# Gated cross-attention block with a top-1 expert layer on one core: the orders of calls on all four engines ahead of the third expert laid anew

**Profile.** One profiled execution on the slowest core, in us unless ns is written; L12 is line 12 of the kernel. 1 busy time (PEld: TensorE's weight loads), 2 busy tenths in 40 slices (PEclk: granted clock), 3 DMA queues, 4 the chain that ended last, 5 costly groups with the idle time before them and its releaser, 6 DMA issues.

```text
span 108.0 us, 2201 instructions
## 1 busy us (share of the span) xinstructions
PE 95.5 (88%) x740; PEld 81.3 (75%) x740; DVE 84.5 (78%) x243; ACT 72.0 (67%) x158; POOL 58.2 (54%) x102
## 2 busy tenths in 40 slices
PE   0986897989949999899999999999999999999940
PEld 0333666778626788789789998999989999899930
DVE  1499999999787499999889189999968669397510
ACT  5015899999979996945950658997848748496000
POOL 6064759877796899974877401442704307052141
PEclk9999999999999999999999999999999999999999
DMA  1999399999917414310488999997999200001011
GB/s 16 310 336 293 135 388 304 375 380 386 351 46 249 146 53 141 133 61 9 118 344 237 383 351 414 341 419 279 387 373 333 97 0 15 33 0 55 0 49 49
DMA packets 14602, 22.66 MB, mean 210 GB/s; under 512 B 1287, under 2 KB 13063, under 8 KB 13568
## 3 DMA queue, kind: packets, MB, share of 16 engines
q1 hardware_dynamic: 13824, 20.46, 53.2%
q0 software_dynamic: 768, 2.07, 5.7%
HBM read 20.46 MB, written 2.10 MB: 209 GB/s over the span
## 4 chain that ended last, share of the span: by engine, by line
PE 52%; DVE 30%; issue 5%; ACT 4%; DMA 3%; POOL 2%; POOLq 1%; DVEq 0%
PE bk L1425 23%; PE bk L1436 12%; PE bk L1438 6%; DVE am L805 4%; DMA x<-in_x 3%; DVE x L886 3%; DVE st L729 3%; DVE am L752 2%; DVE am L758 2%; PE bk L1372 2%; PE bk L1244 2%; PE bk L1409 2%; PE bk L1320 2%; DVE wide_a L826 1%; DVE prio L901 1%
## 5 line engine op out<-in xcount | busy, mean ns | idle before, releaser
L498 POOL DMA_INDIRECT out<-xrow,sidx x8 | 13.6, 1705 | 31.3 <-DVE xrow L1050 29.8
L1425 PE MATMUL bk<-rows_w,w_sb 128*128 128x128 f32 x192 | 23.0, 276 | 0.0
L1425 PEld LDWEIGHTS bk<-rows_w,w_sb 128*128 128x128 f32 x192 | 22.2, 192 | 0.3
L1436 PE MATMUL bk<-w2p,hh 128*128 128x512 f32 x56 | 20.8, 409 | 0.2 <-DVE hl L1038 0.2
L1038 DVE TENSOR_TENSOR hl<-bk,hh 128x512 fp32r<-128x512 f32 x16 | 10.8, 687 | 6.3 <-ACT hh L611 6.3
L1438 PE MATMUL bk<-w2p,hl 128*128 128x256 f32 x56 | 15.7, 281 | 0.0
L590 ACT ACTIVATE w2p<-w_sb 128x1024 fp32r<-128x1024 f32 x12 | 12.1, 1050 | 5.0 <-PE bk L1438 5.0
L1031 DVE TENSOR_TENSOR w2p<-w_sb,w2p 128x1024 fp32r<-128x1024 f32 x12 | 14.2, 1220 | 0.4
L1244 PE MATMUL bk<-identb,upper 128*128 128x512 bf16 x40 | 11.4, 419 | 2.6 <-POOL upper L311 2.6
L1436 PEld LDWEIGHTS bk<-w2p,hh 128*128 128x128 f32 x56 | 10.6, 189 | 2.9 <-issue 0.7
L604 ACT ACTIVATE bk<-bk 128x512 f32<-128x512 f32 x16 | 9.4, 585 | 2.8 <-PE bk L1425 2.7
(11 more groups left out here) (177 smaller groups left out, 227.9 us busy)
## 6 DMA issues: line engine op xcount, KB each, us to landing
w_sb<-in_w SPq DMA_DIRECT2D x12, 1024.0 KB, 6.5
x<-in_x SPq DMA_DIRECT2D x4, 256.0 KB, 3.6
cw<-in_ctx_gu SPq DMA_DIRECT2D x4, 256.0 KB, 4.1
cw<-in_w SPq DMA_DIRECT2D x1, 1024.0 KB, 5.2
out<-x SPq DMA_DIRECT2D x4, 256.0 KB, 2.5
x<-in_w SPq DMA_DIRECT2D x1, 1024.0 KB, 4.7
wide_a<-in_w SPq DMA_DIRECT2D x1, 1024.0 KB, 5.0
wide_b<-in_w SPq DMA_DIRECT2D x1, 1024.0 KB, 8.6
```

Source lines behind the costliest of these rows:

```text
L498: nc.gpsimd.indirect_dma_start(out_rows, bass.IndirectOffsetOnAxis(ap=sidx[:, e:e + 1], axis=0), yo[:, e % 2, :], None, bounds_check=last_ ...
L1425: ins = nc.tensor.matmul(HB[e % 2][:, m, n * C:(n + 1) * C], wv[:, k, f:f + P], xgT[:, e % B, k], start=(k == 0), stop=(k == K - 1))
L1436: nc.tensor.matmul(YB[e % 2], hh[:, e % 2, n], w2p[:, e % 2, n].rearrange("p a d -> p (a d)"), start=(n == 0), stop=False)
```

**Timings so far.**

- three timed runs: 109.66, 110.89, 111.19 us; median 110.89
- profiled execution: 109.87 us, of which the span from first to last instruction is 108.0 us
- busy over the span: PE 95.5 us (88%), DVE 84.5 (78%), ACT 72.0 (67%), POOL 58.2 (54%)
- chain that ended last: PE 52%, DVE 30%, issue 5%, ACT 4%, DMA 3%, POOL 2%

**Computes.**

```python
def smooth_quant_linear(x, w):                 # both sides scaled per column, then rounded per row
    s  = sqrt(max(amax_col(x), EPS) / max(amax_col(w), EPS)); s = max(s, EPS)
    xs, ws = x / s, w * s
    x_scale = max(amax_row(xs), EPS) / 127;  w_scale = max(amax_row(ws), EPS) / 127
    return round(xs / x_scale) @ round(ws / w_scale).T * x_scale * w_scale.T
def expert_forward(xe, guw, dw):
    gate, up = split(smooth_quant_linear(xe, guw))
    return smooth_quant_linear(silu(gate) * up, dw)
x = x + tanh(g_xattn) * vmap(expert_forward)(layernorm(x), fside, ctx)      # 4 sequences
x = x + tanh(g_ffn) * moe(layernorm(x), w_gate, w1, w2)
# moe: softmax of 8 logits, top 1, at most 128 tokens of 1024 per expert in order of arrival;
# h = gelu(tokens @ w1[e]) (256 -> 1024), out = h @ w2[e] (1024 -> 256), times the gate, added back
```

**Modification.** The lists of calls of POOL, ACT, DVE and PE are put in another order up to the third expert. No function changes, no call is added or taken away, and the loops over the later experts and SP's list stay. The diff, with its indentation cut:

```diff
--- before.py
+++ after.py
@@ -432,31 +432,32 @@
 root1(0)
 root1(1)
 root1(2)
-gate_w(0)
 rstd1(3)
 shift1(3)
 norm1(3)
+gate_w(0)
+round1(0, 1)
+gate_w(1)
 round1(0, 0)
-gate_w(1)
-round1(0, 1)
-round1(1, 1)
 root1(3)
 round1(1, 0)
+more_consts()
+gate_w(2)
+round1(1, 1)
+round1(2, 1)
 round1(2, 0)
-row_part(0)
-gate_w(2)
+act_product(0)
 gate_w(3)
-round1(2, 1)
-act_product(0)
 round1(3, 1)
 root2(0)
 round1(3, 0)
 act_product(1)
+act_product(2)
+root2(1)
+root2(2)
+row_part(0)
 row_part(1)
-root2(1)
-act_product(2)
 act_product(3)
-root2(2)
 round2(0)
 root2(3)
 round2(1)
@@ -464,11 +465,10 @@
 scales_out(1)
 row_part(2)
 row_part(3)
+scales_out(2)
 round2(2)
-more_consts()
+scales_out(3)
 round2(3)
-scales_out(2)
-scales_out(3)
 rstd2(0)
 norm2(0, 0)
 norm2(0, 1)
@@ -628,66 +628,66 @@
 norm1(2)
 scale1(0, 1)
 scale1(0, 0)
+scale1(1, 0)
 scale1(1, 1)
-scale1(1, 0)
+scale1(2, 1)
+quantise1(0, 1)
 scale1(2, 0)
-scale1(2, 1)
 quantise1(0, 0)
-quantise1(0, 1)
+quantise1(1, 0)
 quantise1(1, 1)
-quantise1(1, 0)
-quantise1(2, 0)
 move_row1(0)
 move1(0)
 scale1(3, 1)
 scale1(3, 0)
 quantise1(2, 1)
+quantise1(2, 0)
+move_row1(1)
 silu(0)
+quantise1(3, 1)
 move1(1)
-quantise1(3, 1)
-move_row1(1)
+move1(2)
 quantise1(3, 0)
-move1(2)
+move_row1(2)
 silu(1)
-move_row1(2)
+silu(2)
 scale2(0)
 move1(3)
-silu(2)
-tanh_gates()
 move_row1(3)
+scale2(1)
 silu(3)
-scale2(1)
 quantise2(0)
 scale2(2)
+tanh_gates()
 quantise2(1)
 scale2(3)
 move2(0)
+move2(1)
 quantise2(2)
-move2(1)
 quantise2(3)
 square2(0)
 move2(2)
 square2(1)
 move2(3)
+split_high(0, 0)
 square2(2)
 square2(3)
-split_high(0, 0)
+first_turned()
 split_high(0, 1)
-first_turned()
 half_logits()
 gelu_table()
 gelu(0, 0)
 hidden_high(0, 0)
 gelu(0, 1)
 hidden_high(0, 1)
+turned(1)
 split_high(1, 0)
-turned(1)
 turned(2)
+split_high(1, 1)
 gelu(1, 0)
+hidden_high(1, 0)
 gelu(1, 1)
-hidden_high(1, 0)
 hidden_high(1, 1)
-split_high(1, 1)
 turned(3)
 for e in range(2, E):
     split_high(e, 0)
@@ -1073,114 +1073,115 @@
 bn(2)
 guard_w(0)
 aggr(2)
+amax_x(0)
 recip_w(0)
 var(2)
-amax_x(0)
-amax_w(1)
 floor_w(0)
 product_w(0)
+amax_w(1)
+ratio1(0)
 guard_w(1)
-ratio1(0)
+amax_w(2)
 recip_w(1)
 amax_x(1)
 floor_w(1)
+guard_w(2)
 product_w(1)
-amax_w(2)
+recip_w(2)
 ratio1(1)
-guard_w(2)
+bn(3)
 amax_x(2)
-recip_w(2)
-centre_w()
 floor_w(2)
 product_w(2)
 ratio1(2)
-bn(3)
+aggr(3)
+centre_w()
 amax2(0, 1)
-aggr(3)
+var(3)
+amax2(0, 0)
 guard2(0, 1)
-amax2(0, 0)
-var(3)
 guard2(0, 0)
-amax2(1, 1)
+recip2(0, 1)
+mean_eps(2)
+amax2(1, 0)
 recip2(0, 0)
 amax_w(3)
-recip2(0, 1)
-guard2(1, 1)
-amax2(1, 0)
-recip2(1, 1)
-amax2(2, 0)
 guard2(1, 0)
 guard_w(3)
-guard2(2, 0)
+amax2(1, 1)
 recip2(1, 0)
 recip_w(3)
-recip2(2, 0)
+guard2(1, 1)
 amax_x(3)
+recip2(1, 1)
+product_w(3)
 floor_w(3)
-product_w(3)
 ratio1(3)
 amax2(2, 1)
+mean_eps(1)
 damax()
+amax2(2, 0)
+guard2(2, 1)
+recip2(2, 1)
+guard2(2, 0)
+recip2(2, 0)
 dguard()
-guard2(2, 1)
-gate_up(0, 1)
-recip2(2, 1)
+gate_up(0, 0)
 drecip()
-gate_up(0, 0)
 amax2(3, 1)
-mean_eps(1)
 guard2(3, 1)
 recip2(3, 1)
+gate_up(0, 1)
 amax2(3, 0)
+guard2(3, 0)
 dfloor()
-guard2(3, 0)
+mean_eps(0)
 recip2(3, 0)
 amax3(0)
-mean_eps(3)
 ratio2(0)
 gate_up(1, 0)
 gate_up(1, 1)
-mean_eps(2)
 gate_up(2, 0)
+gate_up(2, 1)
 amax3(1)
-gate_up(2, 1)
 ratio2(1)
+amax3(2)
+ratio2(2)
 amax4(0)
 gate_up(3, 0)
-gate_up(3, 1)
 guard4(0)
 recip4(0)
-amax3(2)
-ratio2(2)
-amax3(3)
-mean_eps(0)
+gate_up(3, 1)
 amax4(1)
 guard4(1)
 recip4(1)
+amax3(3)
 ratio2(3)
 amax4(2)
 guard4(2)
 recip4(2)
 amax4(3)
+mean_eps(3)
 guard4(3)
 recip4(3)
 add_x(0)
+add_x(1)
 lmax_(0)
-add_x(1)
+lmax_(1)
 prio_(0)
-lmax_(1)
+prio_(1)
 pmax_(0)
+pmax_(1)
 onehot_(0)
-prio_(1)
-pmax_(1)
+onehot_(1)
 token(0)
-onehot_(1)
+token(1)
 loc_(0)
+hotc_(0)
+loc_(1)
 hot0_(0)
-hotc_(0)
-token(1)
+hot0_(1)
 add_x(2)
-hot0_(1)
 lmax_(2)
 add_x(3)
 prio_(2)
@@ -1192,35 +1193,34 @@
 onehot_(3)
 norm2(2, 1)
 hot0_(2)
+hot0_(3)
 norm2(3, 1)
 loc_(3)
 loc_(2)
 token(2)
-hot0_(3)
-loc_(1)
+token(3)
 hotc_(1)
-token(3)
 hotc_(2)
 hotc_(3)
 first_turned()
 gather_index()
 scatter_index()
 relative_logits()
+split_low(0, 0)
 ovr()
-split_low(0, 0)
 split_low(0, 1)
 hidden_low(0, 0)
 slot_scales()
 hidden_low(0, 1)
 expert_in(1)
+expert_in(2)
 softmax()
-expert_in(2)
 expert_in(3)
+hidden_low(1, 0)
 split_low(1, 0)
-hidden_low(1, 0)
-hidden_low(1, 1)
 split_low(1, 1)
 slot_gates_out()
+hidden_low(1, 1)
 expert_add(0)
 for e in range(2, E):
     if e > 2:
@@ -1465,50 +1465,50 @@
 fill(3, 0, 8)
 turn_x(0)
 turn_x(1)
+mean_w()
 fill(3, 0, 3)
 fill(3, 0, 2)
 turn_x(2)
-mean_w()
-fill(3, 0, 2)
 turn2(0, 1)
 turn2(0, 0)
+turn2(1, 0)
+fill(3, 0, 2)
 fill(3, 0, 4)
 turn2(1, 1)
-turn2(1, 0)
-turn2(2, 0)
 turn2(2, 1)
 turn_x(3)
 rows1(0)
 turn3(0)
+turn2(2, 0)
 rows1(1)
 product1(0)
 turn2(3, 1)
-turn3(1)
 turn2(3, 0)
 rows1(2)
+turn3(1)
+turn3(2)
 product1(1)
-turn3(2)
+product1(2)
 rows1(3)
-product1(2)
 turn3(3)
 turn4(0)
 product1(3)
 fill(0, 1, 3)
 turn4(1)
 fill(1, 1, 6)
-turn4(2)
 turn5(0)
 fill(2, 1, 3)
+turn4(2)
+turn5(1)
 turn4(3)
-turn5(1)
 product2(0)
 product2(1)
 turn5(2)
 fill(3, 1, 1)
 turn5(3)
 positions(0)
+positions(1)
 product2(2)
-positions(1)
 product2(3)
 sort(0)
 sort(1)
```

**Effect.** The kernel now needs 1.0% less time.

| | kernel before | changed kernel |
|---|---|---|
| runs, median | 109.49 to 111.19 us, 110.28 | 108.42 to 109.27 us, 108.75 |
| profiled execution, and its span | 109.87, 108.0 us | 108.64, 106.8 us |

The ratio of the runs is 0.990, with a 95% interval of 0.985 to 0.994: about 1% faster, and clearly off 1. By the bound of 2% it is "the same", as was forecast; 109.3 us was forecast, 0.55 us more than was measured. The two profiled spans differ by 1.2 us, and the forecast had 1.1; the medians differ by 1.5. Ratios, and the ranges of runs given for the experiments, leave out executions over 1.5% longer than the fastest of the same kernel.

A forecast was written before the change was run, and what follows sets the result against it. Bound: the experts' solid PE block, whose start hangs on the front half. Terms 0 - 0.65 - 0.2 - 0.15 to 0.25 + 0 = -1.1 us, from 110.4 to 109.3 us; range 107.9 to 111.1 us.

The forecast's parts named there:

- Step 1: Up to 11.5 us: var(2) later, ratio1(0) earlier, first scale still at 11.46 us; worth 0.
- Step 2: Statistics and root of sequence 3: 1.1 us earlier, but hidden by ACT's full queue; taken at nothing.
- Steps 3 to 5: ACT and DVE around silu(3): silu(2) and scale2(1) earlier, silu(3) unchanged, quantise2(0) 0.65 us earlier at 30.8.
- Step 6: From second quantisation to the residual: gain grows from 0.65 to 0.85 us, with more_consts moved early on POOL.
- Step 7: Routing, sequences 0 and 1 interleaved: gain grows from 0.85 to 1.0, then 1.1 us at hidden(0, 0).
- Step 8: Second expert, hidden_low(1, 1) behind both split_low(1): costs 0, with 0 to 0.4 us of cover.
- DVE's small steps and POOL's roundings: Small DVE steps wait for POOL's roundings, about 1.3 us over four; taken at nothing, other end all on the path.
- A: Rival, slower: gate_up(3, 0) waits for a late act_product(2), sum about +0.4 us, 110.8 us; chance 0.16.
- B: Rival, no change: stalls of 0.65 us at act_product(2) leave 0.45 us of gain, 110.0 us; chance 0.20.
- C: Rival, more: remaining ACT and some DVE idle time also goes, -2.3 us, 108.1 us; chance 0.14.
- D: Rival: experts wait for weights, so nothing is gained, 110.4 us; chance 0.02.

The follow-up runs named there:

- front_only: Kernel before with the new order only up to ratio2(0) on DVE, round1(3, 0) on POOL, quantise1(3, 0) on ACT, turn3(3) on PE; ratio 0.9965.
- routing_only: Kernel before with the new order only from add_x(0) to index(3), more_consts landing ahead of round2(2); ratio 0.999 to the kernel before.
- front_noconst: front_only with more_consts left behind round2(2), as in the kernel before; ratio 0.996 to the kernel before.
- consts_late: Changed kernel with more_consts back in its old place ahead of round2(3); ratio 0.998 to the kernel before.
- knot_only: Kernel before with the new order only from where front_only's part ends to recip4(3), row_part(3), quantise2(3), turn5(3); more_consts ahead of act_product(1); ratio 1.0085.
- knot_clean: knot_only with more_consts left behind round2(2), as in the kernel before; ratio 1.013 to the kernel before.
- pairs_old: Changed kernel with turn4(2) ahead of turn5(0), turn4(3) ahead of turn5(1), quantise2(2) ahead of move2(1), as before; ratio 0.987 to the kernel before.
- consts_only: Kernel before with only more_consts moved, to behind round1(1, 0) on POOL; ratio 0.998 to the kernel before.
- no_expert_part: Changed kernel with the old order behind the routing, in the first two experts; ratio 0.984 to the kernel before.
- fewer_fills: Changed kernel with 9 instead of 14 filler matmuls at the start of PE's list; ratio 0.989 to the kernel before.
- pairs_fills: Changed kernel with the old order of pairs_old and 11 instead of 14 fillers at the start; ratio 0.987 to the kernel before.

**Why the prediction was right, step by step.**

- **The bound** (experts as a solid block, so the start of hidden(0, 0) is all): right. From hidden(0, 0) to the end it is 58.75 us against 58.77, and 1.18 us at hidden(0, 0) became 1.2 us of span.
- **Step 1** (0 up to the first scale): 11.46 was forecast, 11.65 measured. turn_x(0) came at 8.04 instead of 7.12 us, behind slower fillers (last section), and the order has a share. It puts var(2) behind amax_x(0), which waits for turn_x(0). So rstd1(2) on POOL waits longer for var(2), and shift1(2) and root1(0) stand behind it. POOL of the kernel before, then of the changed kernel:

```profile
8.89 0.69 POOL L335 TENSOR_TENSOR rs<-ve,mhalf 128x2 f32<-128x2 f32 x1 [1.32 <-DVE ve L742]
```

```profile
9.65 0.69 POOL L335 TENSOR_TENSOR rs<-ve,mhalf 128x2 f32<-128x2 f32 x1 [2.11 <-DVE ve L742]
```

  From the start of amax_x(0) to the first scale it takes 2.72 to 2.74 us in the five kernels with the old front, and 2.93 to 2.98 in the nine with the new one. Where turn_x(0) is early this is made good, since amax_x(0) itself then comes earlier (8.43 us in front_only, 8.72 before; first scale 11.37 and 11.46). Where it is late it is not: with turn_x(0) at 8.57 to 8.59, the first scale is at 11.96 in routing_only, which has the old front, and at 12.17 and 12.19 in front_noconst and consts_late, which have the new one. The walk had var(2) late, but with turn_x(0) on time. No run moved var(2) by itself.
- **Step 2** (the front is worth nothing, hidden by ACT's queue): **wrong as a statement on the part**, though most times in it were about right (root1(3) came at 19.17 for 18.7). From the first scale ACT ran ahead of the old order: silu(1) at 26.48 - 11.65 = 14.83 against 15.20 before. Alone the front is worth about 0.3 us, and without it the knot has no gain to give. I had priced each part in the one order that has all of them, and then read the terms as if each were its own.
- **Steps 3 to 5** (silu(2), scale2(1), the pivot on DVE): right. silu(3) at 30.37 for 30.4, scale2(1) at 29.40 for 29.4, gate_up(3, 0) at 29.86 for 29.9, quantise2(0) at 30.70 for 30.8. The gain at quantise2(0) is 0.75 us in span time and 0.94 from the first scale, where the sum had 0.65: this term was too small. front_only and front_noconst have 0.21 and 0.20 us at this place, so most of what was missing can be the front's own share. The pivot was shown by knot_only and knot_clean.
- **Step 6** (to the residual): add_x(0) at 37.04 for about 37.05. That turn5(0) ahead of turn4(2) costs turn4(2) time is shown by DVE's 1.86 us, and that this was slack here by pairs_old. In knot_clean the same pair went with quantise2(2) 0.93 us late. more_consts was mentioned with the right mechanism, but it carried no figure of its own in the sum; undone in the new order (consts_late) it costs 0.75 us of the 1.37, while done in the old order (consts_only) it gives 0.34.
- **Step 7** (routing): right in place. add_x(2) at 41.62 for 41.45, hot0_(2) at 45.02 for 45.0 to 45.05, sorts at 45.49 for 45.45, hidden(0, 0) at 48.05 for 48.1. The routing order gives 0.5 us on top of front and knot; the sum had 0.15 and 0.1 for it. What it gives alone was not measured cleanly.
- **Step 8** (second expert): right, with a little more cover than feared. DVE and PE of the changed kernel, the answers to the earlier trace rows:

```profile
60.67 0.69 DVE L1038 TENSOR_TENSOR hl<-bk,hh 128x512 fp32r<-128x512 f32 x1 [3.06 <-ACT hh L611]
61.27 2.35 DVE L1031 TENSOR_TENSOR w2p<-w_sb,w2p 128x1024 fp32r<-128x1024 f32 x2
...
64.02 0.69 DVE L1038 TENSOR_TENSOR hl<-bk,hh 128x512 fp32r<-128x512 f32 x1
```

```profile
65.28 0.40 PE L1436 MATMUL bk<-w2p,hh 128*128 128x512 f32 x1
```

  hidden_low(1, 1) ends at 64.71, expert_out(1, 1) starts at 65.28: 0.57 us of cover where 0 to 0.4 was worked out. no_expert_part agrees, by what comes behind hidden(0, 0).
- **The number**: in part luck. Behind the first scale the gain was 1.37 us and not 1.1, and 0.19 us of it went at the start, where the sum had 0; so the spans differ by 1.2. The median came out 0.55 us below the forecast, because the medians differ by 1.5 us where the sum had 1.1, and because before's came to 110.28 where 110.4 was taken.
- **DVE's small steps and POOL's roundings.** In the old order four of them took 0.38 to 0.54 us; in the new one the same kinds in that part take at most 0.27, the one at 24.60 with 0.26 among them. So the stalls went away with the order, but little of their 1.3 us was on the path: front_noconst, which loses them too, is 0.26 us shorter. Value zero was nearer than the other end. What the Trainium skill says on the page "SBUF — State Buffer", section "Who interferes with whom" (the second of the two is blocked until the first is done) fits those rows; no run here tried the lock by itself, so that it is the cause stays argued. All four of the old steps end 0.02 us after one of POOL's roundings. "A small DVE step" was too wide, though: a RECIPROCAL at 18.43 us, inside POOL's rounding that starts at 18.33, took 0.15 us; the four are all TENSOR_SCALAR.
- **The rivals.** A's mechanism exists: a late act_product(2) made quantise2(0) late in knot_only. Its condition (act_product(2) ending after 29.7) was not met, with 28.52. B would have needed stalls at the pivot, and ratio2(2) was on time. C was held off by silu(3), which stayed at its place; by the median, though, 108.75 us lies about midway between the forecast's 109.3 and C's 108.1. D: no gap in the expert block.

**What to carry to other kernels.**

The parts of a reordering don't add: here one gained 0.3 us alone, one lost 0.5 to 0.9 alone, and together they gained 0.9. So undo a part from the new order as well as trying it alone before you say what it is worth, and look at where shared work lands in such a hybrid. When a list is rearranged, look for the step that nobody needs yet and that stands ahead of one that everybody waits for; 1.1 us of constants on the least busy engine, put back, took more than half of the gain. A step that is put behind one that waits takes on its wait: var(2) behind amax_x(0) cost 0.2 us wherever turn_x(0) was late. And a long wait of an engine (1.86 us) is no promise: shorten it and see whether the end moves.

**What the runs showed of the hardware.**

The fillers at the start of PE's list do not take the same time from one execution to the next, with the same instructions. The first piece of PE's timeline in the changed kernel, in front_only and in fewer_fills:

```profile
2.65 5.55 PE L1244 MATMUL bk<-identb,upper 128*128 128x512 bf16 x14 [2.65 <-POOL upper L311]
```

```profile
2.64 4.50 PE L1244 MATMUL bk<-identb,upper 128*128 128x512 bf16 x14 [2.64 <-POOL upper L311]
```

```profile
2.64 4.02 PE L1244 MATMUL bk<-identb,upper 128*128 128x512 bf16 x9 [2.64 <-POOL upper L311]
```

14 fillers took 5.55 us in one and 4.50 us in the other. Between 4.6 and 6.6 us PE started 6 of them in the first and 9 in the second, while the granted clock stands at 1.00 in both, so the rows don't name the reason. Wherever turn_x(0) came after 8 us, the first scale came at 11.65 us or later; with turn_x(0) at 7.9 it came at 11.49 and 11.65, and between 6.8 and 7.5 at 11.1 to 11.5 in five executions and at 11.83 in one, pairs_fills. That is up to 1 us between executions, as much as the change itself.

Fewer fillers did not simply bring this forward. Behind 9 and 11 of them the four transposes of turn_x(0) took 0.90 and 1.06 us (fewer_fills, pairs_fills), where the same four took 0.60 to 0.66 behind 14 wherever they show by themselves. So part of the slow time moved into the transposes, which the expectation of pairs_fills had as its second case. That this is why the medians did not fall is not shown.
